# A graph layer with a mixture of experts: the cells of the last 24 source blocks move inside the fused stage, and ELU takes one operation fewer

**Profiler page.** The page is one execution under the profiler, slowest core; times in us unless marked ns, Lnnn a source line. Parts: engine busy times, 40 slices in busy tenths (PEclk is TensorE's granted clock), DMA queues, the critical chain, the costliest instruction groups (busy, mean ns, idle before and its releaser), DMA issues.

```text
span 3357.4 us, 44161 instructions
## 1 busy us (share of the span) xinstructions
PE 2766.1 (82%) x14531; PEld 2367.4 (71%) x14531; DVE 2164.2 (64%) x5436; ACT 1551.3 (46%) x2181; POOL 1982.3 (59%) x1978
## 2 busy tenths in 40 slices
PE   0000236647899999999999999999999999999999
PEld 0000225423688888888888888888888888888888
DVE  7999787633466665666665666656666566666555
ACT  4544234310344544445544444544454544544466
POOL 0000677757776666667666666666666666676600
PEclk9999999866899999999999999999999999999999
DMA  5000553354343333333333333333333333343300
GB/s 193 0 0 19 180 173 95 106 171 119 110 119 102 102 112 109 108 109 95 109 109 109 110 95 109 110 111 109 94 108 113 109 110 100 100 113 107 99 7 10
DMA packets 229710, 341.18 MB, mean 102 GB/s; under 512 B 116229, under 2 KB 161153, under 8 KB 229364
## 3 DMA queue, kind: packets, MB, share of 16 engines
q0 software_dynamic: 94080, 239.39, 24.6%
q1 hardware_dynamic: 135409, 98.97, 10.1%
HBM read 281.98 MB, written 56.02 MB: 101 GB/s over the span
## 4 chain that ended last, share of the span: by engine, by line
PE 75%; DMA 2%; POOL 1%; issue 1%; DVE 0%; ACT 0%; SPq 0%; ACTq 0%; DVEq 0%
PE z L1220 33%; PE acc L1229 22%; PE o L1220 17%; DMA row<-node_table,idx 2%; POOL row L1211 1%; PE tr L1264 1%; PE misc L1252 1%; PE misc L1264 1%; PE tr L1242 1%; PE misc L1250 1%; PE misc L1258 0%; DVE hot L1396 0%; DMA listed<-window_lists 0%; DVE agg L1407 0%; ACT h_hi L1355 0%
## 5 line engine op out<-in xcount | busy, mean ns | idle before, releaser
L1211 POOL DMA_INDIRECT row<-node_table,idx x1764 | 1727.8, 979 | 792.6 <-PE acc L1229 424.3
L1229 PE MATMUL acc<-row,hot 128*128 128x256 f32 x3528 | 983.3, 393 | 84.8 <-DMA row<-node_table,idx 41.5
L1487 DVE TENSOR_TENSOR h_lo<-act_f,h_hi 128x512 fp32r<-128x512 f32 (+1 forms) x800 | 545.5, 682 | 770.0 <-ACT h_hi L1355 769.9
L1354 ACT ACTIVATE act_f<-z,vec_cols 128x512 f32<-128x512 f32 (+1 forms) x800 | 615.8, 770 | 866.5 <-PE z L1220 866.5
L1229 PEld LDWEIGHTS acc<-row,hot 128*128 128x128 f32 x3528 | 661.1, 195 | 231.5 <-DVE hot L1396 75.5
L1355 ACT ACTIVATE h_hi<-z,vec_cols 128x512 fp32r<-128x512 f32 (+1 forms) x800 | 610.4, 763 | 0.0
L1396 DVE TENSOR_SCALAR hot<-cols,rel,edge 128x128 f32<-128x128 f32 x1764 | 546.7, 342 | 62.3 <-PE acc L1229 61.5
L1220 PE MATMUL o<-wo_hi,h_hi 128*128 128x256 f32 x1568 | 506.6, 323 | 0.9 <-DVE y L1499 0.8
L1220 PE MATMUL o<-wo_lo,h_hi 128*128 128x256 f32 x1568 | 442.9, 282 | 0.0
L1220 PE MATMUL o<-wo_hi,h_lo 128*128 128x256 f32 x1568 | 442.1, 282 | 0.0
L1499 DVE SCALAR_TENSOR_TENSOR y<-o,gate,y 128x256 f32<-128x256 f32 x784 | 341.1, 477 | 99.5 <-PE o L1220 93.3
(11 more groups left out here) (177 smaller groups left out, 2900.7 us busy)
## 6 DMA issues: line engine op xcount, KB each, us to landing
row<-node_table,idx POOLq DMA_INDIRECT x1764, 2.8
ln_x<-in_x_dram SPq DMA_DIRECT2D x24, 512.0 KB, 4.9
node_base<-ln_x SPq DMA_DIRECT2D x24, 512.0 KB, 5.7
node_table<-table_rows SPq DMA_DIRECT2D x24, 512.0 KB, 3.0
agg<-node_base SPq DMA_DIRECT2D x24, 512.0 KB, 4.9
out_dram<-y SPq DMA_DIRECT2D x24, 512.0 KB, 3.2
window_lists<-zeros SPq DMA_DIRECT2D x23, 512.0 KB
listed<-window_lists SPq DMA_DIRECT2D x98, 108.0 KB, 3.5
```

What stands on the lines that cost most here:

```text
L1211: pool.indirect_dma_start(row[:, n % NROWS, :], None, T.table[0:T.N, :], bass.IndirectOffsetOnAxis(ap=idx[:, g % 2, c:c + 1], axis=0)) \
L1229: pe.matmul(acc[:, :], hot[:, n % NHOT, :], row[:, n % NROWS, :], start=(c % CHUNKS == 0), stop=(c % CHUNKS == CHUNKS - 1)).then_inc(added, 1)
L1354: act.activation(act_f[:, b, 0:w], z[b][:, 0:w], ACT.Relu, bias=shift, scale=col)
L1487: dve.tensor_tensor(h_lo[layer - 1][:, e % 2, m, 0:w], act_f[:, n % NZ, 0:w], h_hi[layer - 1][:, e % 2, m, 0:w].bitcast(F32), ALU.subtract) \
```

**Old kernel.**

| | before |
|---|---|
| median of 3 runs | 3365.18 us (3357.68 to 3366.14) |
| profiled execution, its own time | 3359.21 us |
| its span | 3357.4 us |
| PE busy over the span | 2766.1 us (82%) |
| POOL busy over the span | 1982.3 us (59%) |
| DVE busy over the span | 2164.2 us (64%) |
| first cell gather of the norm stage | 351.2 us |
| first cell gather of the table stage | 507.8 us |
| first list load of the fused stage | 683.0 us |

**Task.**

```python
x = x + gnn(layernorm(x), src, dst, edge_weight, ...)     # x: 12500 x 256, 200000 edges
x = x + ffn(layernorm(x), ...)                            # 8 experts of two hidden layers, softmax gate
...
def gnn(atom_features, bn_gamma, bn_beta, W, b, edge_row, edge_col, edge_val):
    x = (atom_features - mean) * (bn_gamma / jnp.sqrt(var + EPS)) + bn_beta   # mean, var over the nodes
    x = jax.nn.elu(x)
    h = x @ W.T + b                                       # N x (4 * 256), then one row for each node and band
    h = h.reshape(N, B, F_OUT).transpose(1, 0, 2).reshape(B * N, F_OUT)
    msgs = edge_val[:, None] * h[edge_col]
    return jax.ops.segment_sum(msgs, edge_row, num_segments=N)
```

**Modification.**

`cell_programs` is cut into single turns. The norm stage now moves the cells of blocks 0 to 37, the table stage those of 38 to 73. Those of 74 to 97 are moved in the fused stage: from the 145th row gather on, ahead of every 32nd, GpSimd issues one cell gather and the scatter of the cell gathered five turns earlier; VectorE clears a cell 48 chunks after its gather's place. SyncE waits for these scatters before it loads the list of group 18. In the two early stages VectorE's clears are spread evenly over the steps (before: two to a step until none was left). ELU is computed as max(exp(min(x, 0)) - 1, x) in one operation instead of a maximum with an addition and then a sum. The cells' bounds and places stay in SBUF for the whole kernel.

```diff
-    def gpsimd(pool):
-        for i in range(len(windows) + LAG):
-            if i < len(windows):
...
+    def turn(pool, i):
+        if i < n:
+            wait_turns(pool, moved[i % NB], 16 * (i // NB))
+            pool.indirect_dma_start(run[:, i % NB, :, :]..., None, T.sorted, ...).then_inc(brought[i % NB], 16)
+        if i >= LAG:
+            o = i - LAG
+            pool.wait_ge(cleared, o + 1)
+            pool.indirect_dma_start(T.lists, ..., run[:, o % NB, :, :]..., None).then_inc(moved[o % NB], 16)
...
-    def vector(dve, step):
-        for i in range(2 * step, min(2 * step + 2, len(windows))):
+    def clear_share(dve, step, steps):
+        for i in range(n * step // steps, n * (step + 1) // steps):
             clear(dve, i)
...
# stage_norm, stage_table
-        ... cell_programs(nc, T, S, "n_", range(0, T.WINDOWS // 2))
+        ... cell_programs(nc, T, S, "n_", T.cells_by_stage[0])
-            ... cell_programs(nc, T, S, "t_", range(T.WINDOWS // 2, T.WINDOWS))
+            ... cell_programs(nc, T, S, "t_", T.cells_by_stage[1])
...
# stage_table, VectorE
-                            last = dve.tensor_scalar(pos[:, par, k, 0:w], T.xt[:, k, cols], T.bn_scale[:, k:k + 1],
+                            last = dve.tensor_scalar(given[:, par, k, 0:w], T.xt[:, k, cols], T.bn_scale[:, k:k + 1],
                                                      T.bn_shift[:, k:k + 1], ALU.mult, ALU.add)
...
-                        dve.tensor_scalar(pos[:, par, :, 0:w], pos[:, par, :, 0:w], 0.0, -1.0, ALU.max, ALU.add) \
-                            .then_inc(pos_step[par], 1)
-                        dve.wait_ge(pos_step[par], 2 * turn + 2)
...
-                        dve.tensor_tensor(xe[:, par, :, 0:w], neg[:, par, :, 0:w], pos[:, par, :, 0:w], ALU.add) \
+                        dve.scalar_tensor_tensor(out=xe[:, par, :, 0:w], in0=neg[:, par, :, 0:w], scalar=-1.0,
+                                                 in1=given[:, par, :, 0:w], op0=ALU.add, op1=ALU.max) \
                             .then_inc(elu_ready[par], 1)
...
# stage_fused
+        cell_turns, cell_turn, clear, _, wait_moved = cell_programs(nc, T, S, "f_", T.cells_by_stage[2])
+        FIRST_CELL, CELL_EVERY, CLEAR_LAG = 2 * CHUNKS * TG, 32, 48
+        turn_at = {FIRST_CELL + CELL_EVERY * i: i for i in range(cell_turns)}
+        clear_at = {FIRST_CELL + CELL_EVERY * i + CLEAR_LAG: i for i in range(len(T.cells_by_stage[2]))}
+        first_late = T.cells_by_stage[2][0] // TG
...
+                if g == first_late:          # SyncE, ahead of the list of group 18
+                    wait_moved(sp)
...
+                if n in turn_at:             # GpSimd, ahead of row gather n
+                    cell_turn(pool, turn_at[n])
...
+                    if n in clear_at:        # VectorE, ahead of one-hot n
+                        clear(dve, clear_at[n])
...
+        T.cells_by_stage = range(0, 38), range(38, 74), range(74, T.WINDOWS)
```

More of the change, by code:

```diff
@@ L613, in cell_programs @@
     NB, LAG = 8, 5
+    n = len(windows)
     run = S.sb(tag + "cell_run", [ER, NB, RUN, RECORD])
@@ L616, in cell_programs @@
     cleared = S.sem(tag + "cell_cleared")
-    def gpsimd(pool):
-        for i in range(len(windows) + LAG):
-            if i < len(windows):
[L621 to L632, removed]
+    def turn(pool, i):
+        if i < n:
+            wait_turns(pool, moved[i % NB], 16 * (i // NB))
+            pool.indirect_dma_start(run[:, i % NB, :, :].rearrange("p r e -> p (r e)"), None, T.sorted,
+                                    bass.IndirectOffsetOnAxis(ap=T.cell_from[:, windows[i]:windows[i] + 1], axis=0)) \
+                .then_inc(brought[i % NB], 16)
+        if i >= LAG:
+            o = i - LAG
+            pool.wait_ge(cleared, o + 1)
+            pool.indirect_dma_start(T.lists, bass.IndirectOffsetOnAxis(ap=T.cell_to[:, windows[o]:windows[o] + 1], axis=0),
+                                    run[:, o % NB, :, :].rearrange("p r e -> p (r e)"), None) \
+                .then_inc(moved[o % NB], 16)
     def clear(dve, i):
@@ L638, in clear, with wait_moved @@
                                  op0=ALU.is_lt, op1=ALU.mult).then_inc(cleared, 1)
-    def vector(dve, step):
-        for i in range(2 * step, min(2 * step + 2, len(windows))):
+    def clear_share(dve, step, steps):
+        for i in range(n * step // steps, n * (step + 1) // steps):
             clear(dve, i)
[L644 to L648, removed]
+    def wait_moved(eng):
+        for b in range(min(n, NB)):
+            eng.wait_ge(moved[b], 16 * len(range(b, n, NB)))
+    return n + LAG, turn, clear, clear_share, wait_moved
 def stage_norm(nc, T):
@@ L671, in stage_norm @@
         step, col_std_ready = S.sem("bn_step"), S.sem("bn_std_ready")
-        cell_gpsimd, cell_vector, cell_vector_rest = cell_programs(nc, T, S, "n_", range(0, T.WINDOWS // 2))
+        cell_turns, cell_turn, _, clear_share, wait_moved = cell_programs(nc, T, S, "n_", T.cells_by_stage[0])
         with nc.Block() as block:
@@ L696, in _ @@
             def _(pool):
-                cell_gpsimd(pool)
+                for i in range(cell_turns):
+                    cell_turn(pool, i)
+                wait_moved(pool)
             @block.vector
@@ L730, in _ @@
                 written_out(T.NG, NB, (0, measure), (1, normalise), (2, measure_columns),
-                            beside=lambda s: cell_vector(dve, s))
+                            beside=lambda s: clear_share(dve, s, T.NG + 2))
                 dve.wait_ge(step, 1)
@@ L748, in _ @@
                 dve.wait_ge(step, 8)
-                cell_vector_rest(dve, T.NG + 2)
             @block.tensor
@@ L791, in stage_table @@
     with Stage(nc) as S:
-        pos = S.sb(tag + "elu_pos", [P, 2, KD, GROUP])
+        given = S.sb(tag + "elu_in", [P, 2, KD, GROUP])
         neg = S.sb(tag + "elu_neg", [P, 2, KD, GROUP])
@@ L796, in stage_table @@
         ps = S.ps(tag + "ps_table", [P, 4, GROUP])
-        neg_ready, pos_step, exp_ready, elu_ready, products, bank_read, stored = [
-            S.sems(tag + n, 2) for n in ("neg_ready", "pos_step", "exp_ready", "elu_ready", "products", "bank_read",
+        neg_ready, given_ready, exp_ready, elu_ready, products, bank_read, stored = [
+            S.sems(tag + n, 2) for n in ("neg_ready", "given_ready", "exp_ready", "elu_ready", "products", "bank_read",
                                          "rows_stored")]
         if not extra:
-            cell_gpsimd, cell_vector, cell_vector_rest = cell_programs(nc, T, S, "t_", range(T.WINDOWS // 2, T.WINDOWS))
+            cell_turns, cell_turn, _, clear_share, wait_moved = cell_programs(nc, T, S, "t_", T.cells_by_stage[1])
         def bands(eng, run):
@@ L844, in combine @@
                         for k in range(KD):
-                            last = dve.tensor_scalar(pos[:, par, k, 0:w], T.xt[:, k, cols], T.bn_scale[:, k:k + 1],
+                            last = dve.tensor_scalar(given[:, par, k, 0:w], T.xt[:, k, cols], T.bn_scale[:, k:k + 1],
                                                      T.bn_shift[:, k:k + 1], ALU.mult, ALU.add)
-                        last.then_inc(pos_step[par], 1)
-                        dve.wait_ge(pos_step[par], 2 * turn + 1)
-                        dve.tensor_scalar(pos[:, par, :, 0:w], pos[:, par, :, 0:w], 0.0, -1.0, ALU.max, ALU.add) \
-                            .then_inc(pos_step[par], 1)
-                        dve.wait_ge(pos_step[par], 2 * turn + 2)
+                        last.then_inc(given_ready[par], 1)
+                        dve.wait_ge(given_ready[par], turn + 1)
                         dve.wait_ge(exp_ready[par], turn + 1)
                         wait_turns(dve, products[par], 2 * turn)
-                        dve.tensor_tensor(xe[:, par, :, 0:w], neg[:, par, :, 0:w], pos[:, par, :, 0:w], ALU.add) \
+                        dve.scalar_tensor_tensor(out=xe[:, par, :, 0:w], in0=neg[:, par, :, 0:w], scalar=-1.0,
+                                                 in1=given[:, par, :, 0:w], op0=ALU.add, op1=ALU.max) \
                             .then_inc(elu_ready[par], 1)
@@ L872, in run @@
                     else:
-                        written_out(T.NG, 2, (0, combine), (1, add_bias), beside=lambda s: cell_vector(dve, s))
-                        cell_vector_rest(dve, T.NG + 1)
+                        written_out(T.NG, 2, (0, combine), (1, add_bias), beside=lambda s: clear_share(dve, s, T.NG + 1))
                 bands(dve, run)
@@ L1093, in stage_fused @@
         raw_piece = y
+        cell_turns, cell_turn, clear, _, wait_moved = cell_programs(nc, T, S, "f_", T.cells_by_stage[2])
[3 more added lines that the diff above has]
+        first_late = T.cells_by_stage[2][0] // TG
+        assert max(turn_at) < CHUNKS * TG * (first_late - 3)
         piece_loaded = S.sems("piece_loaded", RAWS)
@@ L1596, in gnn_and_mixture @@
         T.vec_cols = K.sb("vec_cols", [P, 4, T.EX * KD])
```

(7 more changed lines are left out.)

**Effect.** Run time went down by 1.6%.

The kernel takes 3309.23 us (median of 4 runs, 3307.03 to 3313.80) against 3364.28 us before (4 runs, 3357.68 to 3366.14): the ratio is 0.9842, with a 95% interval of 0.9824 to 0.9859, so about 55 us less. The profiled execution took 3308.70 us, and its span went from 3357.4 to 3307.0 us, 50.4 us less.

A forecast was written before the change was run, and what follows sets the result against it. Prediction: GpSimd's cells bound the table stage, VectorE the norm stage, TensorE is always busy in the fused stage; 38 + 15 - 2 = 51 us off 3365 is about 3314; predicted 3313 us, 3301 to 3330 us 8 times in 10.

The forecast's parts named there:

- sum of 51 us: Whole kernel: 38 us saved in the table stage plus 15 in the norm stage, less 2 in the fused stage.
- The table stage: 38 us forecast: Table stage, bound by GpSimd and its cells: 36 cells instead of 49, 38 us saved, not 42.
- its 18.6 us: Table stage: VectorE loses 18.6 us of the ELU operation and falls from 118 us to some 95 us of work.
- near 4.2 us a step and jostle: Table stage: TensorE, GpSimd and VectorE then all lie near 4.2 us a step and disturb each other; 38 us saved, not 42.
- GpSimd's 42 us: Table stage: with 36 cells GpSimd needs about 117 us instead of about 160 us, 42 us less.
- 106, 117 and 95 us: Table stage: the work expected there of TensorE (106 us), GpSimd with 36 cells (about 117) and VectorE (some 95).
- The norm stage: 15 us forecast: Norm stage, bound by VectorE: eleven clears fewer give 3 us, most of 17 us waiting for cells goes; 15 us saved.
- The fused stage: 2 us forecast: Fused stage: 24 cells there are absorbed by 16 row buffers between GpSimd and TensorE; 2 us left for the delay.
- the way to a slower kernel: Fused stage: each cell's two transfers delay TensorE's row gathers in full, 79 us back, kernel about 3393 us; slower: chance 0.02.

**Why the prediction was right.**

The predicted 3313 us, with 3301 to 3330 us, stands against 3309.23 us measured (before: 3364.28). The main cause of the gain is that GpSimd has fewer cells to move in the two stages ahead of the fused one, which together became 55.7 us shorter in the traces, and finds the time for them in the fused stage, which became 6.1 us longer. The prediction named the right cause: in the two stages ahead of the fused stage GpSimd had more indirect DMAs to issue than their other work could cover, and in the fused stage it has time to spare. That its sum of 51 us came so close to the 50.4 us between the two traces is in part luck: its terms were 2.3 and 0.4 us too low for the two early stages and 4.1 us too low for the cost in the fused stage, and these cancel.

- **The table stage: 38 us forecast, 40.3 us in the traces.** GpSimd issues 13 cells fewer there: 49 cells took 159.8 us (3.26 us each), 36 take 119.3 us (3.31 us each). Nothing else in the change does it by itself. With 49 cells left in each early stage, and both the new ELU and the even spread of the clears in place, the kernel took 3357.7 us against 3361.6 us before; with the cells moved and the old ELU put back, 3311.1 us.
- **What the even spread of the clears gives beside fewer cells was not tested.** The prediction counted it among the reasons for the norm stage's gain. It was in place in every kernel with fewer cells, and with 49 cells it changes little, since two clears a step then fill 25 of the stage's 27 or 26 steps anyway. An estimate says that it may be needed: two cells take GpSimd 6.5 us (2 times 3.26) where a step of the changed table stage takes 4.6 us (119.3 us over 26 steps), so with two clears a step VectorE would have waited for cells in the first 18 steps and had none left for the last 8.
- **The ELU operation.** The prediction took its 18.6 us off VectorE's work and put none of them into the sum, since VectorE waited for cells anyway. That held: with it and the even spread, but no cell moved, the table stage was 3.5 us shorter, while VectorE's wait for cells went from 35.5 to 46.9 us. Beside the moved cells VectorE with the old ELU (113.8 us busy in 122.2 us) just became slower than GpSimd, which then waited 12.7 us for clears; the stage took 138.1 us, against 134.9 us with the new ELU and 132.7 us in another trace of the same table stage code. So the new ELU gives a few microseconds there, how many is not well known, and the kernel's time doesn't show them.
- **That TensorE, GpSimd and VectorE would all lie near 4.2 us a step and jostle** was wrong, and is where 4 us of GpSimd's 42 us were held back. Over 25 groups the prediction's own 106, 117 and 95 us are 4.2, 4.7 and 3.8 us, with GpSimd still clearly the slowest. GpSimd waited 0.9 us for VectorE's clears, so 40.5 of the 42 us came. TensorE's 106 us were no floor: the same 392 matmuls are busy 92 us now, on average 394 ns each where they were 430, with the granted clock at 0.96 where it was 0.91 over the same part of the stage. TensorE stood idle for the next ELU for 28 us in the stage where it had been 58 us. The prediction took an engine's busy time in a stage in which it waits for what it needs.
- **The norm stage: 15 us forecast, 15.4 us in the traces, for a reason that was half wrong.** The prediction called the stage bound by VectorE and put part of its waiting down to the cells being cleared two to a step. Spreading the clears evenly without taking cells away left the stage at 155.6 us (156.6 before): its 49 cells at about 3 us kept it there. With 38 cells VectorE's wait for cells is 0.0 us and GpSimd waits 23.8 us for VectorE. The stage was set by GpSimd's cells before and goes by VectorE's work now (124.5 us busy of 141.2). A further cell taken from it should bring little more than its clear, 0.28 us of VectorE, until VectorE has less to do; no run tried it.
- **The fused stage: 2 us forecast, 6.1 us more in the trace.** Of these 2.7 us lie in the experts' stretch (2467.9 us, and 2467.1 us with the old ELU, against 2465.2 us in both traces without cells there), 0.1 us a cell, near the 2 us forecast. The other 3.4 us lie in the gathers of the first groups, where no more than one cell gather stands; this stretch took 196.4 and 197.9 us in the two traces without cells in the fused stage and 197.8 to 199.8 us in the three with them, so the change is not shown to be their cause.
- **That a cell's transfers could hold up TensorE's row gathers in full** (the way to a slower kernel) did not happen: from the start of the experts on TensorE waited for no row. GpSimd can make up 3 us within 32 row gathers, since before the change it stood idle about 8 us for every 32 of them until TensorE had freed a buffer (409.4 us over 1616 gathers). The way's sum was off by 2 us: 79 us against a saving of 53 us is 26 us over the time before, about 3391 us and not 3393, which counts the 2 us of the fused stage twice. Part of it does happen at four times the density: with a cell ahead of every 8th gather TensorE waited 25.0 us for rows and the kernel took 3348.8 us in its one run, 40 us of the gain gone.

**What to carry to other kernels.**

Work that an engine does on the side sets a stage's time when that engine never waits and the others wait for it; it is then worth moving whole to a stage where it has idle time, at a spacing at which it can catch up, and the price is to be read there from the spacing (24 cells lengthened the experts by 2.7 us ahead of every 32nd row gather and by 46.7 us ahead of every 8th) and not from the sum of durations. Ask of each stage which engine comes next: the norm stage gave 15 of the 33 us that 11 cells cost (11 times 3.04), because VectorE took over as the slowest; the table stage gave 37 us with the old ELU, where VectorE had just become the slowest, and 40 us with the new one. An operation fewer on an engine that waits anyway shows in its idle column and not in the time.

**What the runs showed of the hardware that had not been expected.**

GpSimd's descriptors take longer beside some operations of VectorE. Those of one scatter of the table stage took 1.21 us in the median before and up to 1.74 us. In the kernel before, the 11 cell transfers of that stage that no operation of VectorE overlapped took 1.19 to 1.23 us, and the 12 that began under the sum at the end of ELU (L855, on 128x1024 fp32 in SBUF) took 1.56 to 1.71 us. VectorE's own times vary as well: the in-place maximum and addition of the old ELU on 128x1024 fp32 in SBUF (L850) took 0.69 or 0.77 us in 22 of 24 cases before, and 1.07 to 1.09 us in 16 of 24 with the cells moved and the old ELU kept. A transfer of GpSimd overlapped every one of them, so no trace shows that it is GpSimd that stretches them. The timeline of the kernel before shows transfers of either length (start, length, engine, line, what):

```profile
559.92 0.77 DVE L850 TENSOR_SCALAR elu_pos<-elu_pos 128x1024 f32<-128x1024 f32 x1
559.97 1.21 POOL L628 DMA_INDIRECT window_lists<-t_cell_run,cell_to  x1 [0.30 <-issue]
560.72 1.23 DVE L855 TENSOR_TENSOR elu<-elu_neg,elu_pos 128x1024 f32<-128x1024 f32 x1
561.48 1.56 POOL L622 DMA_INDIRECT t_cell_run<-sorted_edges,cell_from  x1 [0.30 <-issue]
...
566.35 0.69 DVE L850 TENSOR_SCALAR elu_pos<-elu_pos 128x1024 f32<-128x1024 f32 x1
566.40 1.73 POOL L628 DMA_INDIRECT window_lists<-t_cell_run,cell_to  x1 [0.30 <-issue]
567.08 1.22 DVE L855 TENSOR_TENSOR elu<-elu_neg,elu_pos 128x1024 f32<-128x1024 f32 x1
```

The transfer at 566.40 us began under the operation of L850 and took 0.5 us longer than the one at 559.97 us, which began under the same operation; the one at 561.48 us began under L855, which reads two tiles of SBUF, and took 0.35 us longer. The Trainium skill, SBUF — State Buffer, under SBUF: two separate sides, says that VectorE's faster mode locks GpSimd out of a shared port so that it can't write DMA descriptors. The transfer at 566.40 us agrees with it; the one at 559.97 us, of the usual length under the same operation, shows that the operation alone does not decide it, and no run isolated what does. Nor is the longer or shorter descriptor work shown to follow the ELU operation: with the new ELU the table stage's gathers and scatters took 1253 and 1322 ns on average with no cell moved, and 1346 and 1365 ns in the changed kernel, against 1336 and 1321 ns before and 1281 and 1277 ns with the cells moved and the old ELU kept. Two traces of the same table stage code (cells ahead of every 32nd and of every 8th row gather) gave 1346 and 1397 ns for the gathers, so such means wander by as much from run to run.
